# ScalarE's eight copies into the accumulators: each placed at most one square behind the end of its down unit

## The chip, the cores and the metric

The kernel runs on the 8 cores of one Trainium2 chip. The cores do the same work on different tokens and do not talk to each other, so there is one program and eight spans. The metric is device time in microseconds (us) of the slowest core. The engines of a core are TensorE (PE; its weight loads are PEld), VectorE (DVE), ScalarE (ACT), GpSimd (POOL) and SyncE (SP). Each runs its own queue in order and waits on semaphores for the others. In this kernel POOL and SP are the queues that issue the transfers.

## The reference

The input is x of shape (4, 2048, 2048). One layer is computed, with a state-space block and then a gated feed-forward block, each between two normalisations:

```python
x = x + _layernorm(_L0_attn_ref(_layernorm(x), ...))     # normalise, project to 96, conv of 3, silu,
                                                         # selective scan over 16 states, project to 2048, + residual
x = x + _layernorm(_L0_ffn_ref(_layernorm(x), ...))

def _mlp(x, gw, uw, dw):
    g = x @ gw.T
    u = x @ uw.T
    return g * jax.nn.sigmoid(g) * u @ dw.T
shared = _mlp(x, sh_gate, sh_up, sh_down)                # 2048 -> 8192 -> 2048
routed = _mlp(x, r_gate, r_up, r_down) * comb_w[:, None] # 2048 -> 1024 -> 2048; comb_w: top 2 of 8 logits
```

## The kernel before

A core owns 1024 tokens, as 8 tiles of 128 (`tt` 0 to 7); tiles 0 to 3 are group 0, tiles 4 to 7 group 1. The state-space block runs first, and most of the time after it is the feed-forward block: 10 passes over slabs of the hidden dimension. A pass has gate and up products (which give `s_h`) and then down products, which multiply `s_h` with the down weights `s_wdbuf` and are added into the accumulators `s_facc` in SBUF.

The order on each engine is written out by hand, one function for each engine (`pe_program`, `act_program`, `dve_program`, `pool_program`, `sp_program`); no planner moves anything.

The change lies where pass 0 meets the end of the state-space block. Group 0 is ready early, and its pass 0 is run while group 1 is still being finished. Its eight **down units** are numbered here 0 to 7 (`dn(0, v // 2, v % 2)`); a unit is 16 products of 512 columns (L677) in two halves of 8. Between the halves and behind them PE does the work of group 1:

- `out_half(tt, c2)` (L595): half a tile of the state-space block's output, 1024 of 2048 columns, in two products. DVE reads it in `m_half` (L1440), which counts `v_mr`. The next half waits for that count.
- `turn(tt)` (L608): 16 transposes of the normalised tile `s_zt`. ACT copies the result to `s_z4T` in `turned` (L1040), which counts `a_zT`. A turn of tile 5 and later waits for the `turned` before it, and for its own `z_of`.

PE's order from the middle of unit 3 on is: unit 3's second half, unit 4's first half, `out_half(6,1)`, unit 4's second half, `turn(4)`, unit 5's first half, `out_half(7,0)`, its second half, unit 6's first half, `out_half(7,1)`, its second half, `turn(5)`, all of unit 7, the gate half of pass 1's first unit (L631), `turn(6)`, the up half, the gate half of the next unit, `turn(7)`.

The results of units sit in PSUM in two slots, so a unit waits until the unit two before it is read. For the eight down units ACT reads them: `d_copy(c4, pr)` (L1048) copies 1024 columns from PSUM to `s_facc`. **Copy i** below is the one of unit i, so `d_copy(1, 0)` is copy 2 and `d_copy(3, 0)` is copy 6. Each copy counts `v_ev`. Unit 4 waits for copy 2, unit 5 for copy 3, unit 6 for copy 4, unit 7 for copy 5, the first gate unit of pass 1 for copy 6 and the second for copy 7.

The same ACT queue holds group 1's statistics. For each tile there are two squares of half a tile, `sq3` (L1008), whose sums DVE's `v3` (its last instruction is L1452) needs; `r3` (L1020, L1022), a reciprocal root from that; DVE's `x2` (L1457), the new residual; the square of the whole tile, `sq4` (L1016); DVE's `v4` (L1466); `r4` (L1026, L1028, L1030); and DVE's `z_of` (L1473), the normalised tile that `turn` takes. DVE's order at this place is: `v3(5)`, `z_of(4)`, `x2(5)`, `m_half(6,1)`, `v4(5)`, `m_half(7,0)`, `v3(6)`, `z_of(5)`, `x2(6)`, `m_half(7,1)`, `v4(6)`, `v3(7)`, `z_of(6)`, `x2(7)`, `v4(7)`, `z_of(7)`.

Two transfers matter. POOL issues the down weights of units 6 and 7 (L1853) when unit 1 is done. SP issues the load of the last tile of the input, into buffer `s_xtB` (L1986), behind `x2(4)`; `m_half(7,0)` waits for it.

Of the kernel before, what the change touches and what calls it, by code (L numbers as in the profile page):

```python
# [103 lines left out]
def build_program():  # L104
# [159 lines left out]
    def mr(tt):  # L264
        return mrA[tt] if tt < 4 else mrB[tt - 4]

    def col(name_i, tt):
        return gs_col[:, 8 * name_i + tt:8 * name_i + tt + 1]
# [121 lines left out]
    def u_dn(p, c4, pr):  # L390
        return base(p) + len(gu_order(p)) + dn_order(p).index((c4, pr))
# [25 lines left out]
    def q_of(n):  # L417
        return n % 2 if n < 18 else n - 18 if n < 22 else n % 4
# [481 lines left out]
    def act_program(e):  # L900
# [100 lines left out]
        def sq3(tt, c2):  # L1001
            i = 2 * tt + c2
            e.wait_ge(v_mr, i + 1)
            if i:
                e.wait_ge(a_q3, i)
            if tt:
                e.wait_ge(a_q4, tt if c2 else tt - 1)
            e.activation(junk[:, 0:1024], mr(tt)[:, 1024 * c2:1024 * c2 + 1024], AF.Square,  # L1008
                         accum_out=col(C_Q3B if c2 else C_Q3, tt)).then_inc(a_q3, 1)

        def sq4(tt):
            e.wait_ge(v_x2, tt + 1)
            e.wait_ge(a_q3, 2 * tt + 3 if tt != 7 and tt != 3 else 2 * tt + 2)
            if tt:
                e.wait_ge(a_q4, tt)
            e.activation(junk[:], mr(tt)[:], AF.Square, accum_out=col(C_Q4, tt)).then_inc(a_q4, 1)  # L1016

        def r3(tt):
            e.wait_ge(v_v3, tt + 1)
            e.activation(col(C_V, tt), col(C_SQ, tt), AF.Ln, scale=INV_D, bias=EPS).then_inc(a_r3, 1)  # L1020
            e.wait_ge(a_r3, 2 * tt + 1)
            e.activation(col(C_R3, tt), col(C_V, tt), AF.Exp, scale=-0.5).then_inc(a_r3, 1)  # L1022

        def r4(tt):
            e.wait_ge(v_v4, tt + 1)
            e.activation(col(C_DD, tt), col(C_EX, tt), AF.Ln, scale=INV_D, bias=EPS).then_inc(a_r4, 1)  # L1026
            e.wait_ge(a_r4, 2 * tt + 1)
            e.activation(col(C_R4, tt), col(C_DD, tt), AF.Exp, scale=-0.5).then_inc(a_r4, 1)  # L1028
            e.wait_ge(a_r4, 2 * tt + 2)
            e.activation(col(C_B4, tt), col(C_NS4, tt), AF.Copy, scale=col(C_R4, tt)).then_inc(a_b4, 1)  # L1030

        def turned(tt):
            g = tt // 4
            e.wait_ge(p_zT, tt + 1)
            if tt == 0:
                e.wait_ge(p_sq, 16)
            elif tt == 4:
                e.wait_ge(p_y, 24)
                e.wait_ge(v_xs, 48)
            e.activation(z4T[g].rearrange("p (k t) -> p k t", t=512)[:, :, 128 * (tt % 4):128 * (tt % 4) + 128],  # L1040
                         slotT[1 if g == 0 else 3].rearrange("p (k t) -> p k t", t=128),
                         AF.Copy).then_inc(a_zT, 1)

        def d_copy(c4, pr):
            n = u_dn(0, c4, pr)
            e.wait_ge(p_un, n + 1)
            e.wait_ge(v_ev, n)
            e.activation(facc[0].rearrange("p (t x) -> p t x", x=2048)[:, 2 * pr:2 * pr + 2, 512 * c4:512 * c4 + 512],  # L1048
                         slot[q_of(n)].rearrange("p (t x) -> p t x", x=512), AF.Copy).then_inc(v_ev, 1)
# [155 lines left out]
        d_copy(0, 1)  # L1205
        sq3(5, 0)
        sq4(4)
        sq3(5, 1)
        r4(4)
        r3(5)  # L1210
        d_copy(1, 0)
        sq3(6, 0)
        sq4(5)
        d_copy(1, 1)
        sq3(6, 1)
        r4(5)
        r3(6)
        d_copy(2, 0)
        sq3(7, 0)
        turned(4)  # L1220
        sq4(6)
        d_copy(2, 1)
        sq3(7, 1)
        r4(6)
        r3(7)
        turned(5)
        d_copy(3, 0)
        d_copy(3, 1)
        sq4(7)
        r4(7)  # L1230
# [776 lines left out]
    with nc.Block() as block:  # L2007
        @block.sync
        def _(e):
            sp_program(e)  # L2010

        @block.gpsimd
        def _(e):
            pool_program(e)

        @block.tensor
        def _(e):
            pe_program(e)

        @block.vector  # L2020
        def _(e):
            dve_program(e)

        @block.scalar
        def _(e):
            act_program(e)
# [27 lines left out]
```

## Time and profile before

| | us |
|---|---|
| median of 3 runs | 1613.91 (1612.73 to 1613.99) |
| the profiled execution, its own time | 1615.1 |
| span of its slowest core (core 3) | 1613.6 |
| spans of all cores | 1609.5 to 1613.6 |
| PE busy | 1529.4 (95%) |
| DVE busy | 824.5 (51%) |
| ACT busy | 405.6 (25%) |
| POOL busy | 124.4 (8%) |

A busy time is the sum over an engine's instructions. PE's products are pipelined and their ends are modelled: a group of 8 is shown as 1.89 us, but the next group starts 1.73 us after it. Spans between starts are therefore what the prediction adds up.

### The profile page before, as it was taken

To read this page: it belongs to the slowest core of one execution; us is meant where nothing else is said; L and a number is where in the kernel's file an instruction comes from. 1 tells how busy PE (TensorE), PEld (TensorE's weight loads), DVE (VectorE), ACT (ScalarE), POOL (GpSimd) and SP (SyncE) were. 2 spreads that over 40 slices of the span, in tenths; PEclk is the share of its full clock that TensorE was granted. 3 is DMA by queue.
4 is the path that set the end of the run, shared out by engine and by line. 5 is a ranking of instruction groups with operands and counts; after the bars stand their busy time and mean duration, and the time that the engine had idled before them with its cause. 6 is when DMAs were issued, how large, how long until landed. Compare 5 with 4: busy or idle time off the path is not lost.

```text
span 1613.6 us, 21084 instructions; the slowest of 8 cores (1609.5 to 1613.6 us)
## 1 busy us (share of the span) xinstructions
PE 1529.4 (95%) x7100; PEld 692.7 (43%) x7100; DVE 824.5 (51%) x1156; ACT 405.6 (25%) x647; POOL 124.4 (8%) x200
## 2 busy tenths in 40 slices
PE   4685998999999999999999999999999999999996
PEld 2233433544444444444444444444444444444442
DVE  5877686465345434543553214553455355435556
ACT  1657645512022102210220001220121022102245
POOL 3160141000000000000000000000000000000000
PEclk9687999999999999999999999999999999999998
DMA  8965596455344444544444587544444444434464
GB/s 146 196 132 171 110 162 139 105 98 95 72 82 91 79 79 80 98 84 78 79 85 91 99 152 126 98 82 79 79 89 95 79 79 79 95 73 90 83 236 182
DMA packets 27078, 171.41 MB, mean 106 GB/s; under 512 B 4768, under 2 KB 4896, under 8 KB 7648
## 3 DMA queue, kind: packets, MB, share of 16 engines
q0 software_dynamic: 20512, 135.01, 46.0%
q1 hardware_dynamic: 6464, 35.05, 5.9%
q8 instruction: 62, 1.02, 0.3%
q14 instruction: 40, 0.33, 0.1%
HBM read 288.28 MB, written 16.78 MB: 189 GB/s over the span
## 4 chain that ended last, share of the span: by engine, by line
PE 87%; DMA 4%; DVE 3%; issue 3%; ACT 2%; POOL 0%; DVEq 0%; ACTq 0%; SPq 0%; POOLq 0%
PE big L702 46%; PE big L677 27%; PE big L631 7%; PE big L695 3%; DMA s_xcb<-xTc 3%; DVE s_xs L1410 1%; PE big L575 1%; DVE s_dBu L1397 1%; DMA s_o<-ones 1%; PE big L481 0%; PE big L595 0%; PE big L492 0%; ACT s_junk L1016 0%; PE big L608 0%; PE big L472 0%
## 5 line engine op out<-in xcount | busy, mean ns | idle before, releaser
L677 PE MATMUL big<-s_wdbuf,s_h 128*128 128x512 bf16 x2048 | 447.7, 380 | 5.6 <-ACT s_facc L1048 5.6
L677 PEld LDWEIGHTS big<-s_wdbuf,s_h 128*128 128x128 bf16 x2048 | 200.7, 98 | 250.1 <-issue 10.8
L702 PE MATMUL big<-s_xsum,s_gubuf 128*128 128x512 f16 x976 | 230.6, 379 | 0.0
L702 PE MATMUL big<-s_z4T,s_wsum 128*128 128x512 f16 x976 | 230.6, 379 | 0.0
L1517 DVE TENSOR_TENSOR s_facc<-big,s_facc 128x1024 f32<-128x1024 f32 x96 | 117.6, 1225 | 207.1 <-PE big L677 207.1
L702 PE MATMUL big<-s_z4T,s_gubuf 128*128 128x512 f16 x976 | 221.9, 379 | 0.0
L631 PE MATMUL big<-s_z4T,s_gubuf 128*128 128x512 f16 x704 | 161.3, 385 | 3.5 <-ACT s_z4T L1040 2.3
L1271 ACT ACTIVATE s_u<-big 128x512 f32<-128x512 f32 x61 | 36.3, 596 | 459.1 <-PE big L702 459.1
L702 PEld LDWEIGHTS big<-s_xsum,s_gubuf 128*128 128x128 bf16 x976 | 95.5, 98 | 115.1
L702 PEld LDWEIGHTS big<-s_z4T,s_wsum 128*128 128x128 bf16 x976 | 95.5, 98 | 115.1
L702 PEld LDWEIGHTS big<-s_z4T,s_gubuf 128*128 128x128 bf16 x976 | 95.5, 98 | 115.2
L702 PE MATMUL big<-s_xsum,s_wsum 128*128 128x512 f16 x488 | 115.3, 379 | 0.0
L631 PEld LDWEIGHTS big<-s_z4T,s_gubuf 128*128 128x128 bf16 x704 | 68.7, 99 | 91.6 <-issue 15.2
L1850 POOL DMA_DIRECT2D s_gubuf<-Wgu x80 | 42.6, 533 | 836.7 <-PE big L702 672.1
L1597 DVE TENSOR_TENSOR s_u<-big,s_u 128x512 f32<-128x512 f32 x61 | 42.2, 692 | 105.7 <-PE big L702 75.2
L1577 DVE TENSOR_TENSOR s_u<-s_u,big 128x512 f32<-128x512 f32 x61 | 42.0, 688 | 100.8 <-PE big L702 100.8
L1591 DVE TENSOR_TENSOR s_u<-big,s_u 128x512 f32<-128x512 f32 x61 | 42.2, 692 | 80.4 <-PE big L702 80.4
L1279 ACT ACTIVATE s_u<-big 128x512 f32<-128x512 f32 x61 | 36.5, 598 | 170.1 <-PE big L702 170.1
L702 PEld LDWEIGHTS big<-s_xsum,s_wsum 128*128 128x128 bf16 x488 | 47.8, 98 | 57.6
L1247 ACT ACTIVATE s_gs<-s_u 128x512 bf16<-128x512 f32 x61 | 38.5, 631 | 135.0 <-DVE s_u L1577 135.0
L1582 DVE TENSOR_TENSOR s_h<-s_u,s_gs 128x512 bf16<-128x512 f32 x61 | 42.3, 693 | 54.3 <-ACT s_gs L1247 54.3
L1253 ACT ACTIVATE s_gs<-s_u 128x512 bf16<-128x512 f32 x61 | 38.6, 632 | 112.3 <-DVE s_u L1597 112.3
(218 smaller groups left out, 1238.8 us busy)
## 6 DMA issues: line engine op xcount, KB each, us to landing
s_gubuf<-Wgu POOLq DMA_DIRECT2D x80, 1024.0 KB, 8.7
s_wdbuf<-Wdn POOLq DMA_DIRECT2D x40, 1024.0 KB, 8.7
s_xcb<-xTc POOLq DMA_DIRECT2D x16, 512.0 KB, 24.7
s_x2e<-x_stash SPq DMA_DIRECT2D x8, 1024.0 KB, 14.0
out<-s_x2e SPq DMA_DIRECT2D x7, 1024.0 KB, 3.9
x_stash<-s_mrA SPq DMA_DIRECT2D x6, 1024.0 KB, 6.5
s_xtA<-xtok SPq DMA_DIRECT2D x4, 1024.0 KB, 9.8
s_xtB<-xtok SPq DMA_DIRECT2D x4, 1024.0 KB, 7.5
```

Source lines behind the costliest of these rows:

```text
L631: m = e.matmul(slot[q_of(n)][:, 512 * up:512 * up + 512], gubuf[gu_at(L)][:, 2048 * up + 128 * kk:2048 * up + 128 * kk + 128], z4T[g][:, 5 ...
L677: m = e.matmul(slot[q_of(n)][:, 512 * b:512 * b + 512], h_sb[g][:, o:o + 128], wdbuf[wd_at(G)][:, 512 * k:512 * k + 512], start=(k == 0), ...
L695: m = e.matmul(slot[q_of(n)][:, 512 * b:512 * b + 512], h_sb[g][:, o:o + 128], wdbuf[wd_at(4 * (NP - 1) + 2 * c2 + b)][:, 512 * k:512 * k ...
L702: m = e.matmul(bank(s, i)[:, :], w[:, 128 * kk:128 * kk + 128], x[:, 512 * kk:512 * kk + 512], start=(start and kk == 0), stop=(kk == 7), ...
L1247: e.activation(gs_t[0][:], u2_t[:], AF.Silu).then_inc(a_sg, 1)
L1253: e.activation(gs_t[1][:], u3_t[:], AF.Silu).then_inc(a_sg, 1)
L1517: e.tensor_add(f, s, f).then_inc(v_ev, 1)
L1577: e.tensor_sub(u2_t[:], u2_t[:], bank(s, "Y")[:, :]).then_inc(v_cm, 1)
L1582: e.tensor_mul(h_sb[0][:, 512 * k:512 * k + 512], u1_t[s % 2][:], gs_t[0][:]).then_inc(v_h0, 1)
L1591: e.tensor_sub(u1_t[s % 2][:], bank(s, "Z")[:, :], u1_t[s % 2][:]).then_inc(v_cm, 1)
L1597: e.tensor_sub(u3_t[:], bank(s, "Y")[:, :], u3_t[:]).then_inc(v_cm, 1)
L1850: e.dma_start(out=gubuf[gu_at(L)][:], in_=Wgu_h[8 * slab_of(L // 8) + L % 8]).then_inc(d_gu[gu_at(L)], 16)
```

## The change

Only the order of calls in ACT's queue differs, around copies 2 to 7, with `turned(4)` one place earlier as well. No instruction is added or removed, and no wait inside a call is altered; the other four engines' programs are the same.

```diff
         d_copy(0, 1)
         sq3(5, 0)
         sq4(4)
+        d_copy(1, 0)
         sq3(5, 1)
         r4(4)
         r3(5)
-        d_copy(1, 0)
         sq3(6, 0)
+        d_copy(1, 1)
         sq4(5)
-        d_copy(1, 1)
+        d_copy(2, 0)
         sq3(6, 1)
         r4(5)
         r3(6)
-        d_copy(2, 0)
+        turned(4)
+        d_copy(2, 1)
         sq3(7, 0)
-        turned(4)
+        d_copy(3, 0)
         sq4(6)
-        d_copy(2, 1)
         sq3(7, 1)
         r4(6)
         r3(7)
         turned(5)
-        d_copy(3, 0)
         d_copy(3, 1)
         sq4(7)
```

ACT's queue before, from `sq3(5, 1)` to copy 3 (`s_facc` is written by the copies, `s_mrA` and `s_mrB` are the tiles that are squared):

```order
L1008 ACTIVATE s_junk,s_cols<-s_mrA_113 128x1024
L1026 ACTIVATE s_cols<-s_cols 128x1
L1028 ACTIVATE s_cols<-s_cols 128x1
L1030 ACTIVATE s_cols<-s_cols 128x1
L1020 ACTIVATE s_cols<-s_cols 128x1
L1022 ACTIVATE s_cols<-s_cols 128x1
L1048 ACTIVATE s_facc_68<-big 128x2x512
L1008 ACTIVATE s_junk,s_cols<-s_mrB_137 128x1024
L1016 ACTIVATE s_junk,s_cols<-s_mrA_113 128x2048
L1048 ACTIVATE s_facc_68<-big 128x2x512
```

The same place now:

```order
L1048 ACTIVATE s_facc_68<-big 128x2x512
L1008 ACTIVATE s_junk,s_cols<-s_mrA_113 128x1024
L1026 ACTIVATE s_cols<-s_cols 128x1
L1028 ACTIVATE s_cols<-s_cols 128x1
L1030 ACTIVATE s_cols<-s_cols 128x1
L1020 ACTIVATE s_cols<-s_cols 128x1
L1022 ACTIVATE s_cols<-s_cols 128x1
L1008 ACTIVATE s_junk,s_cols<-s_mrB_137 128x1024
L1048 ACTIVATE s_facc_68<-big 128x2x512
```

Copy 2 stood behind `sq3(5, 1)`, `r4(4)` and `r3(5)`, and stands ahead of all three; copy 3 stood behind `sq4(5)`, and now directly behind `sq3(6, 0)`.

ACT's queue before, from copy 4 to copy 5 and the square behind it (`s_z4T` is written by `turned`):

```order
L1048 ACTIVATE s_facc_68<-big 128x2x512
L1008 ACTIVATE s_junk,s_cols<-s_mrB_138 128x1024
L1040 ACTIVATE s_z4T_53<-big 128x16x128
L1016 ACTIVATE s_junk,s_cols<-s_mrB_137 128x2048
L1048 ACTIVATE s_facc_68<-big 128x2x512
L1008 ACTIVATE s_junk,s_cols<-s_mrB_138 128x1024
```

The same place now, from the end of `r3(6)`:

```order
L1022 ACTIVATE s_cols<-s_cols 128x1
L1040 ACTIVATE s_z4T_53<-big 128x16x128
L1048 ACTIVATE s_facc_68<-big 128x2x512
L1008 ACTIVATE s_junk,s_cols<-s_mrB_138 128x1024
L1048 ACTIVATE s_facc_68<-big 128x2x512
L1016 ACTIVATE s_junk,s_cols<-s_mrB_137 128x2048
L1008 ACTIVATE s_junk,s_cols<-s_mrB_138 128x1024
```

The two copies here are 5 and 6. Copy 4 has gone ahead of `sq3(6, 1)`, and `turned(4)` leads; copy 5 stands before `sq3(7, 0)` and copy 6 behind it, both ahead of `sq4(6)`.

## Rows read from the trace of the kernel before

**Rows 1.** Busy time by stretch: start:end, us, each engine, clock, DMA share, GB/s.
```profile
301.00:1598.00 1297.00, 1297.00 (x6118) 589.48 (x6116) 603.68 (x847) 233.96 (x377) 53.84 (x102) 1.00 0.47 94
```
**Rows 2.** Order of time, TensorE: start us, us, line, operation, count [idle before <-releaser].
```profile
261.01 1.89 PE L677 MATMUL big<-s_wdbuf,s_h 128*128 128x512 bf16 x8
265.21 2.80 PE L677 MATMUL big<-s_wdbuf,s_h 128*128 128x512 bf16 x8 [2.31 <-ACT s_facc L1048]
267.81 1.06 PE L595 MATMUL big<-s_outTb,s_ybf 96*128 96x512 bf16 x2
268.66 2.28 PE L677 MATMUL big<-s_wdbuf,s_h 128*128 128x512 bf16 x8
270.78 1.06 PE L608 MATMUL big<-s_identb,s_zt 128*128 128x128 f16 x16
271.67 1.89 PE L677 MATMUL big<-s_wdbuf,s_h 128*128 128x512 bf16 x8
273.40 0.60 PE L595 MATMUL big<-s_outTb,s_ybf 96*128 96x512 bf16 x2
273.83 1.89 PE L677 MATMUL big<-s_wdbuf,s_h 128*128 128x512 bf16 x8
278.32 1.89 PE L677 MATMUL big<-s_wdbuf,s_h 128*128 128x512 bf16 x8 [2.59 <-ACT s_facc L1048]
...
283.93 3.61 PE L677 MATMUL big<-s_wdbuf,s_h 128*128 128x512 bf16 x16 [0.67 <-ACT s_facc L1048]
288.71 3.61 PE L631 MATMUL big<-s_z4T,s_gubuf 128*128 128x512 f16 x16 [1.17 <-ACT s_facc L1048]
```
**Rows 3.** Order of time, ScalarE.
```profile
260.98 1.06 ACT L1008 ACTIVATE s_junk<-s_mrA 128x1024 bf16<-128x1024 f32 x1
...
263.94 1.02 ACT L1048 ACTIVATE s_facc<-big 128x1024 f32<-128x1024 f32 x1
...
267.18 1.91 ACT L1016 ACTIVATE s_junk<-s_mrA 128x2048 bf16<-128x2048 f32 x1 [1.18 <-DVE s_mrA L1457]
...
269.09 1.00 ACT L1048 ACTIVATE s_facc<-big 128x1024 f32<-128x1024 f32 x1
...
282.66 1.02 ACT L1048 ACTIVATE s_facc<-big 128x1024 f32<-128x1024 f32 x1
283.56 1.06 ACT L1008 ACTIVATE s_junk<-s_mrB 128x1024 bf16<-128x1024 f32 x1
...
285.40 0.19 ACT L1020 ACTIVATE s_cols<-s_cols 128x1 f32<-128x1 f32 x1
...
285.79 1.86 ACT L1040 ACTIVATE s_z4T<-big 128x2048 f16<-128x2048 f16 x1
287.55 2.14 ACT L1048 ACTIVATE s_facc<-big 128x1024 f32<-128x1024 f32 x2
```
**Rows 4.** Order of time, VectorE.
```profile
263.36 1.35 DVE L1473 TENSOR_SCALAR s_zt<-s_mrA,s_cols 128x2048 f16<-128x2048 f32 x1
264.62 2.35 DVE L1457 SCALAR_TENSOR_TENSOR s_mrA<-s_mrA,s_cols,s_xtB 128x2048 f32<-128x2048 f32 x1
...
274.10 1.28 DVE L1440 SCALAR_TENSOR_TENSOR s_mrB<-s_xtB,s_cols,big 128x1024 f32<-128x1024 f32 x1 [3.38 <-PE big L595]
```
**Rows 5.** Busy time by stretch: first the slowest core, then core 4.
```profile
265.00:271.00 6.00, 5.79 (x22) 2.40 (x23) 3.63 (x7) 4.45 (x6) 0.00 (x0) 0.72 0.94 225
...
272.00:283.00 11.00, 8.41 (x44) 3.82 (x43) 7.07 (x17) 8.73 (x16) 1.38 (x1) 0.84 1.01 236
```
**Rows 6.** Order of time, the issues on GpSimd's and SyncE's queues.
```profile
255.67 0.59 POOL L1853 DMA_DIRECT2D s_wdbuf<-Wdn  x1 [11.46 <-PE big L677]
...
258.76 0.33 SPq L1986 DMA_DIRECT2D s_xtB<-xtok  x1
```
**Rows 7.** Transfers issued from 250 to 262 us: size, median us to landing.
```profile
s_wdbuf<-Wdn POOLq DMA_DIRECT2D x1, 1024.0 KB, 13.3
s_xtB<-xtok SPq DMA_DIRECT2D x1, 1024.0 KB, 12.2
```

## The prediction

> **What bounds the kernel now.** I read the busy time by stretch first. From 301 to 1598 us TensorE is busy for all of the 1297 us at a granted clock of 1.00 [rows 1]: whatever the other engines do there, PE sets the time, and a microsecond that PE saves ahead of 301 us is a microsecond off the end, as long as what the later stages wait for comes earlier too. So the question is what PE does in the stretch of the diff, from unit 3's second half on, and I read PE in order of time there [rows 2]. The reader is to look at the starts and at the brackets. Four times PE stands idle, and each time ScalarE's copy into `s_facc` (L1048) is named as what ended it.
>
> The whole gap between starts, beyond what the work itself takes, is what counts. Undisturbed, a half unit takes 1.73 us from start to start (271.67 to 273.40), an `out_half` 0.43 (273.40 to 273.83), a turn 0.89 (270.78 to 271.67) [rows 2]. With these:
>
> - unit 4 could start at 261.01 + 1.73 = 262.74 and starts at 265.21: 2.47 us, for copy 2;
> - unit 6 could start at 273.83 + 1.73 = 275.56 and starts at 278.32: 2.76 us, for copy 4;
> - unit 7 could start at 278.32 + 1.73 + 0.43 + 1.73 + 0.89 = 283.10 and starts at 283.93: 0.83 us, for copy 5;
> - the first gate unit could start at 283.93 + 3.46 = 287.39 and starts at 288.71: 1.32 us, for copy 6.
>
> Together 7.38 us [rows 2]. The names are trustworthy: copy 2 starts at 263.94 and lasts 1.02 [rows 3], and unit 4 starts 0.25 us behind its end. It was not late for its data: unit 2 was over before 261 us. It stood behind a square and two small groups, the second of which waited for DVE.
>
> There is a second loss. Behind the gap at 265.21 the same work takes longer from start to start: 2.60 for a half unit instead of 1.73, 0.85 for an `out_half` instead of 0.43, and 2.12 for the next half: 0.87 + 0.42 + 0.39 = 1.68 us [rows 2]. The granted clock from 265 to 271 is 0.72 on this core, so part of that stretch ran at 1.2 GHz and the rest at 2.4. On core 4 it dips later, to 0.84 over 272 to 283 [rows 5], the stretch of units 5 to 7. The dip isn't tied to one kind of work, and both places lie among the gaps, so I put it down to PE's pauses.
>
> **What the change does, step by step.** Nothing is added or removed; six copies and one `turned` move in ACT's queue. I walk the new order with the old spacings: 0.92 for a copy and 1.84 for a half square with the three small `r4` behind it, 0.39 for `r3`, 1.76 for `turned`, 1.91 for a whole square (267.18 to 269.09) [rows 3]; for a half square alone I take its 1.06.
>
> Copy 2 takes the place of `sq3(5,1)` at 260.98 [rows 3], ends at 262.0 and releases unit 4 at 262.25, before PE is there at 262.74. The 2.47 go. Then `sq3(5,1)` runs at 261.9, `r3(5)` at 263.75, `sq3(6,0)` at 264.15, and copy 3 at 265.2, ending at 266.2; unit 5 is due at 267.5 (unit 4's first half to 264.47, `out_half(6,1)`, second half to 266.63, `turn(4)`), so it doesn't wait.
>
> The price is on the statistics. `z_of(4)` started at 263.36 [rows 4]; with `r4(4)` one copy later it starts at about 264.0, and the `x2(5)` behind it, 1.26 us on and 2.35 long [rows 4], ends at 267.6. `turn(4)` wants the tile at 266.6, and z is done by 265.4. `sq4(5)` follows at 267.8, copy 4 at 269.7, ending at 270.75 and releasing unit 6 at 271.0. Unit 6 is due at 267.52 + 1.73 + 0.43 + 1.73 = 271.41. So the 2.76 go, with 0.4 to spare. `m_half(6,1)` ends at 268.9, 0.35 ahead of the `out_half(7,0)` at 269.25.
>
> What is late next is a transfer. `m_half(7,0)` could start at about 270.3, but its input tile is issued at 258.76 [rows 6] and lands 12.2 us later [rows 7], at 270.96. It was hidden before, since that instruction started at 274.10 [rows 4]. Copy 4 of before started at 278.32 - 0.25 - 1.02 = 277.05, and `r3(6)` ahead of it at 276.6, 2.5 us behind the start of `m_half(7,0)`. So now `r3(6)` comes at 273.5, `turned(4)` at 273.9, ending at 275.75, and copy 5 at 275.65, ending at 276.7. PE is ready for `turn(5)` at 271.41 + 1.73 + 0.43 + 1.73 = 275.30 and gets it at 275.95; unit 7, due at 276.84, starts at 276.95. So the 0.83 of before go and about 0.75 come back, at the turn.
>
> From there ACT runs without a break: half square 276.6, copy 6 at 277.6, `sq4(6)` 278.5, half square and `r4(6)` 280.45, `r3(7)` 282.3, `turned(5)` 282.7, ending at 284.5. The first gate unit is due at 276.95 + 3.46 = 280.4, and copy 6 ended at 278.65: the 1.32 go. But `turn(6)` is due at 283.85 and needs `turned(5)`: it starts at 284.7, a new wait of 0.85. Before, it had none, since its PE position came at 292 us. `turn(7)` is due at 284.7 + 0.89 + 3.46 + 3.46 = 292.5. The last `z_of` ends by my walk at about 291.1 and `turned(6)` at 291.4, so it just passes. The activations of pass 1's first units come after that and are wanted at 297 us.
>
> The down weights of units 6 and 7 are issued at 255.67 [rows 6] and land 13.3 us later [rows 7], at 269.0; they are wanted at 271.4. They stay hidden by 2.4.
>
> The slow products: with gaps of 0.65, 0.1 and 0.85 in place of 2.47, 2.76, 0.83 and 1.32, I take all of the 1.68 as gained. The ends are 1.68 (the clock stays up) and 0 (it falls once anyhow). The nearest row for the value is the gap of 0.67 ahead of unit 7, behind which the 16 products take 3.61 [rows 2], full speed.
>
> Here a rule of the Trainium skill speaks against me. "TensorE: Matmul & The Clock Gate", in "HAM oscillation — how this bites in real kernels", ties the fall of the clock to pauses, and by it a pause as short as these need not cost any; the fall would then belong to the thin work of the whole stretch since the scan and could come again. By the page the sum would be the one without the 1.68.
>
> **The sum.** 7.38 + 1.68 - 0.75 - 0.85 = 7.46, so 7.5 us. The profiled execution takes 1615.1, its span 1613.6; it would take 1607.6, with a span of 1606.1. The median of the runs is 1613.91, 1.2 below the profiled time, and gives 1613.9 - 7.5 = 1606.4.
>
> **Rivals.**
> - *The clock falls all the same.* For it: core 4 slows in another part of the stretch than core 3 [rows 5], so the fall is not tied to one gap. Against: both cores fall inside this stretch with its gaps, and none falls in the 1297 us after it. Gain 7.38 - 1.6 = 5.8, time 1608.1.
> - *ACT's and DVE's chain becomes the bound.* Copies 2 to 6 each go ahead of a step of the chain from square to normalised tile: 5 x 0.92 = 4.6 us on it. I count 1.6 of that at PE because the rest fits in slack; but the slack is 0.35 at `out_half(7,0)`, 0.4 at copy 4 and 1 at `turn(7)`. If all 4.6 reach PE the gain is 9.06 - 4.6 = 4.5 and the time 1609.4. For it: ACT has no idle time from 275.6 to 284.5. Against: `turn(7)` sees the sum of the delays and passes.
> - *A hidden wait stands just behind the copies*, so that the change doesn't do what it says: the down weights. Unit 6 is now due at 271.4; if they landed 5 us behind that, 2.5 of the gain would be left, time 1611.4. They land at 269.0 [rows 6, 7], so little speaks for it.
> - *Slower than before: the load of the last input tile.* It lands while weights and the stash of `x2` share the queues, and in the new order the chain from `m_half(7,0)` has no slack, so each microsecond of a later landing is one at PE. It has to land 7.5 us later than 270.96 to eat the gain, and 10.7 later, at 281.7, to make the kernel slower by 0.2%; with a landing at 283 the time is 1618.5. The issue isn't moved and nothing new shares the rings before it lands; against it stands that 22.9 us of landing are needed where 12.2 are seen [rows 7].
>
> **How the numbers follow.** The forecast has 0.66; the clock that falls 0.18; the chain 0.09; the hidden wait 0.04; the late load 0.03. About 0.2% of the time, 3.2 us, is what a measurement tells from no change. The forecast, the clock rival and most of the chain's lie beyond it: 0.92 faster. The hidden wait and the chain's far end give 0.05 the same, the late load 0.03 slower. The low end of the range is a run in which neither turn waits (9.06 off, 1604.8) less some scatter, 1604.3. The high end takes in the clock rival and the chain's 1609.4: 1609.5.
>
> **What would show it.** In the new trace: no idle time of PE named for L1048, or under 0.3 us in all; the `PE <- ACT` waits of 0.5 to 1 us now at `turn(5)` and `turn(6)` (L608); half units 1.73 apart throughout, clock 1.00 from 261 to 284; `m_half(7,0)` starting at the landing of the load, near 271; PE's gate unit of pass 1 starting at 280.4 in place of 288.7; 301 to the end unchanged but for the shift. The prediction is wrong if `turn(7)` waits, if `out_half` waits for `v_mr`, or if the products behind the scan slow down in another place.

## The result

The changed kernel takes 1607.6 us in the median of six runs, against 1613.95 for the kernel before. The ratio is 0.9959, with a 95% interval of 0.9945 to 0.9974: 0.26% to 0.55% faster. Two of the six runs had one die at a lower clock for most of their length; the ratios, and the medians from here on, are those of the undisturbed runs, which are 1607.0 for four runs of the changed kernel and 1613.9 for five of the one before. Five more runs in a later comparison gave a median of 1606.1 against 1613.7, ratio 0.9958 (0.9945 to 0.9971). The forecast was 1606.4, with a range of 1604.3 to 1609.5.

First the head of the new page, with the line of the down units' products. It is core 4 that is slowest now:

```profile
span 1604.6 us, 21084 instructions; the slowest of 8 cores (1598.9 to 1604.6 us)
PE 1528.0 (95%) x7100; PEld 693.2 (43%) x7100; DVE 824.7 (51%) x1156; ACT 404.4 (25%) x647; POOL 123.6 (8%) x200
...
L677 PE MATMUL big<-s_wdbuf,s_h 128*128 128x512 bf16 x2048 | 446.3, 380 | 0.0
```

The span is 9.0 us shorter than before, the profiled execution's own time is 1606.1, also 9.0 less. That is more than the median shows, because the cores enter the changed stretch at different times from run to run: the first `out_half` started at 250.2 us on the slowest core before, and at 247.6 on the slowest one now, and nothing that was changed lies ahead of it. The idle time ahead of L677, which was 2.31 + 2.59 + 0.67 before [rows 2], is 0.0.

For the work of the change itself I therefore use a length that starts and ends at PE's own instructions: from the start of `out_half(4,0)`, the first product at L595 in this place, to the start of `turn(7)`, the last one at L608. I call it **the stretch**. On the slowest core before it was 49.75 us (250.21 to 299.96). Here is PE in order of time in the changed kernel, core 4 (start us, us; it answers to [rows 2]):

```profile
247.59 1.02 PE L595 MATMUL big<-s_outTb,s_ybf 96*128 96x512 bf16 x4 [1.28 <-DVE s_ybf L1421]
...
258.39 3.62 PE L677 MATMUL big<-s_wdbuf,s_h 128*128 128x512 bf16 x16
261.84 0.60 PE L595 MATMUL big<-s_outTb,s_ybf 96*128 96x512 bf16 x2
262.28 1.89 PE L677 MATMUL big<-s_wdbuf,s_h 128*128 128x512 bf16 x8
264.00 1.06 PE L608 MATMUL big<-s_identb,s_zt 128*128 128x128 f16 x16
...
266.62 0.60 PE L595 MATMUL big<-s_outTb,s_ybf 96*128 96x512 bf16 x2
267.06 3.62 PE L677 MATMUL big<-s_wdbuf,s_h 128*128 128x512 bf16 x16
270.58 0.59 PE L595 MATMUL big<-s_outTb,s_ybf 96*128 96x512 bf16 x2
...
273.88 1.05 PE L608 MATMUL big<-s_identb,s_zt 128*128 128x128 f16 x16 [0.98 <-ACT s_z4T L1040]
274.90 3.61 PE L677 MATMUL big<-s_wdbuf,s_h 128*128 128x512 bf16 x16
278.35 3.62 PE L631 MATMUL big<-s_z4T,s_gubuf 128*128 128x512 f16 x16
282.81 1.05 PE L608 MATMUL big<-s_identb,s_zt 128*128 128x128 f16 x16 [0.84 <-ACT s_z4T L1040]
283.69 7.07 PE L631 MATMUL big<-s_z4T,s_gubuf 128*128 128x512 f16 x32
290.60 1.06 PE L608 MATMUL big<-s_identb,s_zt 128*128 128x128 f16 x16
```

The reader is to see that no bracket names L1048 any more. The second half of unit 3 and the first of unit 4 are one group of 16 products at 258.39; unit 5's second half and unit 6's first one are one at 267.06. Two brackets are new, both at L608, the turns: 0.98 and 0.84 us, for `turned` (L1040). The stretch is 290.60 - 247.59 = 43.01 us.

What the stretch loses, the whole keeps: from the start of `turn(7)` to the end of the core's span it is 1313.5 to 1314.8 us over the eight cores before and 1312.2 to 1314.6 now.

ScalarE at the same place (it answers to [rows 3]):

```profile
256.27 1.91 ACT L1016 ACTIVATE s_junk<-s_mrA 128x2048 bf16<-128x2048 f32 x1 [0.67 <-DVE s_mrA L1457]
...
258.18 1.00 ACT L1048 ACTIVATE s_facc<-big 128x1024 f32<-128x1024 f32 x1
...
262.43 1.00 ACT L1048 ACTIVATE s_facc<-big 128x1024 f32<-128x1024 f32 x1
264.99 1.91 ACT L1016 ACTIVATE s_junk<-s_mrA 128x2048 bf16<-128x2048 f32 x1 [1.55 <-DVE s_mrA L1457]
...
266.89 1.01 ACT L1048 ACTIVATE s_facc<-big 128x1024 f32<-128x1024 f32 x1
...
271.37 0.20 ACT L1020 ACTIVATE s_cols<-s_cols 128x1 f32<-128x1 f32 x1 [1.57 <-DVE s_cols L1452]
...
271.86 1.88 ACT L1040 ACTIVATE s_z4T<-big 128x2048 f16<-128x2048 f16 x1
273.63 1.02 ACT L1048 ACTIVATE s_facc<-big 128x1024 f32<-128x1024 f32 x1
...
280.80 1.86 ACT L1040 ACTIVATE s_z4T<-big 128x2048 f16<-128x2048 f16 x1
```

And the chain on VectorE that `r3(6)` at 271.37 waits for in the end:

```profile
267.09 0.22 DVE L1466 SCALAR_TENSOR_TENSOR s_cols<-s_cols 128x1 f32<-128x1 f32 x1 [0.97 <-ACT s_junk L1016]
269.14 1.28 DVE L1440 SCALAR_TENSOR_TENSOR s_mrB<-s_xtB,s_cols,big 128x1024 f32<-128x1024 f32 x1 [1.83 <-DMA s_xtB<-xtok]
```

`m_half(7,0)` is ready behind the small instruction at 267.09 and waits 1.83 us for the last input tile. ACT then waits 1.57 for it, and `turned(4)` at 271.86 stands behind that, although the transposes it reads were over by 265.1.

The granted clock of the new stretch, and the long run of products behind it (they answer to [rows 5] and [rows 1]):

```profile
258.00:291.00 33.00, 31.18 (x185) 15.36 (x184) 20.18 (x37) 27.16 (x48) 1.58 (x3) 1.00 1.01 217
291.00:1589.00 1298.00, 1298.00 (x6131) 590.22 (x6129) 605.33 (x849) 235.35 (x381) 53.82 (x102) 1.00 0.47 95
```

It is 1.00 in both. No core shows a slow product in this stretch, where all eight did before. Over the eight cores of this run the stretch is 41.3 us on four and 42.8, 43.0, 43.3 and 43.6 on the others; before it was 49.7 on seven and 48.4 on core 4.

### The profile page after: what moved, and what is told of

It is laid out like the page before. It is cut to its first block, busy times and chain, and to the rows that moved or that the text cites. A ratio compares the mean times of both kernels' runs of the same rounds, so it can differ in the third digit from the quotient of the medians.

```text
span 1604.6 us, 21084 instructions; the slowest of 8 cores (1598.9 to 1604.6 us)
## 1 busy us (share of the span) xinstructions
PE 1528.0 (95%) x7100; PEld 693.2 (43%) x7100; DVE 824.7 (51%) x1156; ACT 404.4 (25%) x647; POOL 123.6 (8%) x200
## 4 chain that ended last, share of the span: by engine, by line
PE 88%; DVE 4%; issue 4%; ACT 2%; DMA 1%; POOL 0%; DVEq 0%; ACTq 0%; SPq 0%; POOLq 0%
PE big L702 46%; PE big L677 26%; PE big L631 7%; PE big L695 3%; PE big L575 1%; DVE s_xs L1410 1%; DVE s_dBu L1397 1%; PE big L481 1%; PE big L472 1%; DMA s_xtB<-xtok 1%; PE big L492 1%; DMA s_o<-ones 1%; ACT s_junk L1016 0%; PE big L553 0%; PE big L595 0%
## 5 line engine op out<-in xcount | busy, mean ns | idle before, releaser
L677 PE MATMUL big<-s_wdbuf,s_h 128*128 128x512 bf16 x2048 | 446.3, 380 | 0.0
L677 PEld LDWEIGHTS big<-s_wdbuf,s_h 128*128 128x128 bf16 x2048 | 200.6, 98 | 243.0 <-issue 2.6
L631 PEld LDWEIGHTS big<-s_z4T,s_gubuf 128*128 128x128 bf16 x704 | 68.7, 99 | 90.4 <-issue 13.9
L1597 DVE TENSOR_TENSOR s_u<-big,s_u 128x512 f32<-128x512 f32 x61 | 42.2, 692 | 105.7 <-PE big L702 75.2
L1591 DVE TENSOR_TENSOR s_u<-big,s_u 128x512 f32<-128x512 f32 x61 | 42.2, 692 | 80.4 <-PE big L702 80.4
L702 PEld LDWEIGHTS big<-s_xsum,s_wsum 128*128 128x128 bf16 x488 | 47.8, 98 | 57.6
L1582 DVE TENSOR_TENSOR s_h<-s_u,s_gs 128x512 bf16<-128x512 f32 x61 | 42.2, 693 | 54.3 <-ACT s_gs L1247 54.3
## 6 DMA issues: line engine op xcount, KB each, us to landing
s_x2e<-x_stash SPq DMA_DIRECT2D x8, 1024.0 KB, 13.9
```

The source lines that it names most:

```text
L631: m = e.matmul(slot[q_of(n)][:, 512 * up:512 * up + 512], gubuf[gu_at(L)][:, 2048 * up + 128 * kk:2048 * up + 128 * kk + 128], z4T[g][:, 5 ...
L677: m = e.matmul(slot[q_of(n)][:, 512 * b:512 * b + 512], h_sb[g][:, o:o + 128], wdbuf[wd_at(G)][:, 512 * k:512 * k + 512], start=(k == 0), ...
L702: m = e.matmul(bank(s, i)[:, :], w[:, 128 * kk:128 * kk + 128], x[:, 512 * kk:512 * kk + 512], start=(start and kk == 0), stop=(kk == 7), ...
L1582: e.tensor_mul(h_sb[0][:, 512 * k:512 * k + 512], u1_t[s % 2][:], gs_t[0][:]).then_inc(v_h0, 1)
L1591: e.tensor_sub(u1_t[s % 2][:], bank(s, "Z")[:, :], u1_t[s % 2][:]).then_inc(v_cm, 1)
L1597: e.tensor_sub(u3_t[:], bank(s, "Y")[:, :], u3_t[:]).then_inc(v_cm, 1)
```

## The experiments

Each kernel's stretch was read on all eight cores, with the time from issue to landing of the last input tile (L1986, "the load" below), since this turned out to split the cores in two kinds. Differences of one or two microseconds in the whole time are within what a single run scatters, so the verdicts rest on the stretch. "Slow products" are groups of PE that take longer than 1.89 us for 8 products of 512 columns, or 1.06 in place of 0.60 for the pair at L595.

| kernel | stretch, us, over 8 cores | the load lands, us |
|---|---|---|
| before | 48.4, seven at 49.7 | 8.4 to 12.8 |
| after | four at 41.3, 42.8 to 43.6 | 8.7 to 13.4 |
| e7, after again | four at 41.3, 43.2 to 45.5 | 8.4 to 15.4 |
| e1, copy 2 alone | 48.8 to 51.0 | 8.1 to 14.9 |
| e8, copies 2 and 3 | 45.6 to 47.8 | 9.0 to 12.9 |
| e2, copy 2 put back | 45.3 on six, 43.7 on two | 8.4 to 12.0 |
| e6, copy 4 put back | 43.5 on three, 45.1 on two, 46.9 to 47.6 on three | 8.7 to 13.7 |
| e3, store later | 41.3 on five, 41.5, 41.8, 41.9 | 7.2 to 11.8 |
| e4, `turned(4)` first | 41.3 on five, 42.1, 42.2, 42.4 | 8.7 to 13.7 |
| e5, both | 41.3 on eight | 7.2 to 11.4 |
| e9, both and copy 6 on DVE | 41.1 on six, 41.5, 41.7 | 7.3 to 12.9 |
| e10, e5 and weights later | 41.3 on eight | 7.6 to 10.6 |

### Copy 2 alone

```diff
         sq4(4)
+        d_copy(1, 0)
         sq3(5, 1)
         r4(4)
         r3(5)
-        d_copy(1, 0)
         sq3(6, 0)
```

> The kernel before, with copy 2 alone moved to its new place (ahead of the square of tile 5's second half). Measured from the start of the first output product (out_half(4,0)) to the start of turn(7), which was 49.7 us on seven cores before and 41.3 to 43.6 after. Theory A (each gap ahead of a down unit belongs to its own copy, and the slow products follow whichever gap is there): the gap of 2.3 us ahead of unit 4 is gone on every core, unit 6's gap stays (2.6, perhaps larger, since the statistics behind copy 2 come 0.65 us later while PE arrives earlier), and about 1.7 us of slow products still appear on some cores, now behind unit 6's gap. Theory B (the slow products belong to unit 4's gap alone): they vanish on every core. Theory C (the chain of ACT and DVE sets the time and the gap only moves): unit 6's gap grows by what unit 4's loses, 2.5 us, and the stretch stays at 49.7. Under A the stretch is 47 to 49; under B about 46.

It took 1614.0 us against 1613.6 for the kernel before, one run each: no gain is seen. PE on core 0:

```profile
264.06 1.06 PE L608 MATMUL big<-s_identb,s_zt 128*128 128x128 f16 x16
268.20 1.89 PE L677 MATMUL big<-s_wdbuf,s_h 128*128 128x512 bf16 x8 [3.08 <-ACT s_facc L1048]
...
270.36 1.89 PE L677 MATMUL big<-s_wdbuf,s_h 128*128 128x512 bf16 x8
274.86 1.89 PE L677 MATMUL big<-s_wdbuf,s_h 128*128 128x512 bf16 x8 [2.61 <-ACT s_facc L1048]
```

Unit 4's gap is gone on every core, and unit 5 at 268.20, which had waited on one core only and for 0.19 us, now waits 3.08 us for copy 3. ACT shows why:

```profile
258.23 1.00 ACT L1048 ACTIVATE s_facc<-big 128x1024 f32<-128x1024 f32 x1
...
265.04 1.91 ACT L1016 ACTIVATE s_junk<-s_mrA 128x2048 bf16<-128x2048 f32 x1 [2.46 <-DVE s_mrA L1457]
...
266.95 1.00 ACT L1048 ACTIVATE s_facc<-big 128x1024 f32<-128x1024 f32 x1
```

Copy 3 stands behind `sq4(5)` at 265.04, which itself waited 2.46 us for DVE's `x2(5)`. So theory C is nearest, but it had named the wrong unit: the gap moves to unit 5, and unit 6's stays at 2.6. With copy 3 in its old place, what copy 2 gives is taken at the next unit. The slow products appeared on two cores only, behind unit 5's gap, and those have the longest stretches (50.5 and 51.0 against 48.8 to 48.9 on five others). They are not tied to unit 4, which is against theory B. Where they stay away the stretch is 0.9 us shorter than before, less than the 1.68 that they cost there, so the move by itself gains nothing. The other six cores passed the pause of 3.1 to 3.3 us with products at full speed.

### Copies 2 and 3

The edit of e1, and copy 3 ahead of `sq4(5)`:

```diff
         sq3(6, 0)
+        d_copy(1, 1)
         sq4(5)
-        d_copy(1, 1)
```

> The kernel before with copies 2 and 3 in their new places and all else as before. Copy 2 alone left the stretch at 48.8 to 51 because unit 5 then waited 3.1 us for copy 3 behind the whole square. With both, units 4 and 5 don't wait, unit 6 waits 3.3 us or more for copy 4, and units 7 and the first gate unit wait 0.7 and 1.2 as before: the stretch is 46 to 47 us without slow products, 47.5 to 48.5 with them. If it stays above 48.8 on all cores, the order of ACT's work behind unit 6 sets the time and my sum of separate gaps is wrong in kind.

Units 4 and 5 wait on no core. On three cores with a load of 9.0 to 11.0 us and full clock the stretch is 45.6, and the gaps ahead of unit 6, unit 7 and the first gate unit are 2.61, 0.67 to 0.88 and 1.17: the old sizes. So the two copies together take 4.1 us from the 49.7. In the kernel before, 2.47 and 1.68 of its length were unit 4's gap and the slow products behind it, 4.15 together. The slow products came back on four cores, behind unit 6's gap: cores 5 and 6, and cores 0 and 7, whose eight products behind gaps of 4.47 and 4.04 us take 3.54 and 3.21. On core 6, with an early load, they cost little: its gap is 2.61, its stretch 45.75, and what they take is given back by the waits behind them (none at unit 7, 0.45 at the first gate unit). The expected 3.3 us ahead of unit 6 was too much for an early load (2.6), and so were the 46 to 47 us; where the load was late the gap is 2.9 to 4.5. The run took 1611.2 us.

### Copy 2 put back, in the changed kernel

```diff
         sq4(4)
-        d_copy(1, 0)
         sq3(5, 1)
         r4(4)
         r3(5)
+        d_copy(1, 0)
         sq3(6, 0)
```

> The changed kernel with copy 2 alone put back behind r3(5). Theory A: the gap of 2.3 us ahead of unit 4 is back on every core, with slow products behind it on most (1.7 us), and the other three gaps stay away or are small; the stretch from out_half(4,0) to turn(7) is 45 to 47 us. Theory C (chain): the gap is back but the stretch hardly grows, because the later waits at the turns go: 42 to 43.6. Theory B as A, with slow products on all cores.

Theory A. The gap of 2.31 is back on all eight cores. On six the products behind it are slow, and their stretch is 45.3; on two they are not, and it is 43.7, less than theory A had. The whole took 1609.8 us. On core 0:

```profile
263.57 2.65 PE L677 MATMUL big<-s_wdbuf,s_h 128*128 128x512 bf16 x8 [2.31 <-ACT s_facc L1048]
266.01 1.06 PE L595 MATMUL big<-s_outTb,s_ybf 96*128 96x512 bf16 x2
266.86 2.44 PE L677 MATMUL big<-s_wdbuf,s_h 128*128 128x512 bf16 x8
269.14 1.06 PE L608 MATMUL big<-s_identb,s_zt 128*128 128x128 f16 x16
270.03 1.89 PE L677 MATMUL big<-s_wdbuf,s_h 128*128 128x512 bf16 x8
```

The output product at 266.01 takes 1.06 instead of 0.60, and the halves around it 2.65 and 2.44 instead of 1.89. The stretch differs by 1.68 us between the two kinds of core (45.34 and 43.66), and this is the price of one fall of the clock here, with everything else the same. The granted clock from 263.5 to 269.5 us is 0.72 on core 0; on core 2, one of the two, it is 1.00 from 261 to 267.

### Copy 4 put back, in the changed kernel

```diff
-        d_copy(2, 0)
         sq3(6, 1)
         r4(5)
         r3(6)
+        d_copy(2, 0)
         turned(4)
```

> The changed kernel with copy 4 alone put back behind r3(6). If gaps add, unit 6 waits about 3.3 us (its old 2.6 and the 0.7 to 1.6 by which PE is there earlier), and the stretch is 44.5 to 46. On the slow products: if a single pause of 3 us is enough for TensorE's clock to fall, some cores show 1.06 instead of 0.60 us for an output product behind it and 1.7 us more in the stretch; if the fall needs something that goes before unit 4, none does. I expect it on two or more of the eight cores.

A lone pause is enough, on some cores. The run took 1609.1 us. On the five cores with a landing of up to 11.0 us the gap ahead of unit 6 is 2.6 us; two of them show slow products behind it and a stretch of 45.14, three don't and have 43.46. Core 1 is one of the two, core 3 one of the three:

```profile
269.67 2.99 PE L677 MATMUL big<-s_wdbuf,s_h 128*128 128x512 bf16 x8 [2.61 <-ACT s_facc L1048]
272.46 1.06 PE L595 MATMUL big<-s_outTb,s_ybf 96*128 96x512 bf16 x2
273.31 2.09 PE L677 MATMUL big<-s_wdbuf,s_h 128*128 128x512 bf16 x8
```

```profile
271.00 1.89 PE L677 MATMUL big<-s_wdbuf,s_h 128*128 128x512 bf16 x8 [2.62 <-ACT s_facc L1048]
272.72 0.60 PE L595 MATMUL big<-s_outTb,s_ybf 96*128 96x512 bf16 x2
273.15 1.89 PE L677 MATMUL big<-s_wdbuf,s_h 128*128 128x512 bf16 x8
```

The pause is the same to 0.01 us (2.61 and 2.62) and what follows is not: 2.99 and 1.06 on core 1, 1.89 and 0.60 on core 3. The granted clock from 269.6 to 276 us is 0.73 on core 1 and 1.00 on core 3. Where the load is late the gap is 4.4 to 5.3, since copy 4 then stands behind the chain of `m_half(7,0)`, and all three of these cores show slow products behind it (3.19 to 3.56 for eight). The expected 3.3 us was between the two kinds and met on no core.

The order of e6 differs from that of e8 only by copies 5 and 6 and `turned(4)`, which are in their new places here. On the cores with an early load and full speed the stretch is 43.46 us here and 45.60 there: those three moves give 2.14. The gaps ahead of unit 7 and the first gate unit were 0.83 + 1.32 = 2.15.

### The store of tile 4 behind the landing of the load

```diff
             if tt == 4:
                 e.dma_start(out=xtB[0][:], in_=xtok[7]).then_inc(d_xtB[0], 16)
+                continue
+            if tt == 5:
+                e.wait_ge(d_xtB[0], 32)
+                e.dma_start(out=x2_st[4], in_=mrB[0][:]).then_inc(d_x2s[0], 16)
```

> The changed kernel with the store of tile 4's x2 issued only after the load of the last input tile has landed, so that this load shares the rings with the down weights alone. Theory L (the load is late on half of the cores because the store shares its time): it lands in 9.5 us or less on every core, no wait at out_half(7,1) or turn(5) is left, turn(6) waits 0.48, and the stretch is 41.3 us on all eight. Theory M (it is late for another reason, the down weights or the other cores' traffic): four cores still take 12.6 to 13.4 us and the stretch stays 42.8 to 43.6 there.

In between. The load lands in 7.2 to 11.8 us, 9.8 in the mean, against 10.9 in the changed kernel; no core waits at `turn(5)` for more than 0.2 us. But on three cores it still takes 11.3 to 11.8, so the store is a part of the lateness and not all of it. The time of this kernel (1619.4 us in its profiled run) says nothing of the edit: two cores reached the stretch only at 261 us, and nothing that differs lies ahead of it.

### `turned(4)` ahead of `r3(6)`

```diff
         r4(5)
-        r3(6)
         turned(4)
+        r3(6)
         d_copy(2, 1)
```

> The changed kernel with turned(4) ahead of r3(6), in ACT's idle time of 1.6 us while the last input tile is awaited. Theory A: on the cores with a late load turn(5) no longer waits for turned(4) (0.8 to 1.0 us), turn(6) waits about 0.7, and the stretch falls from 42.8 to 43.6 to about 41.5 to 42; on the cores with an early load r3(6) comes later by up to 1.7 us, x2(6) and sq4(6) with it, and turn(6) waits longer: 41.3 becomes 41.5 to 42.5. The rival: the chain through x2(6) decides on all cores and nothing is gained anywhere, 43 us or more.

With a late load `turn(5)` no longer waits: the cores whose load lands at 13.4 to 13.7 have 42.1 to 42.4, where the changed kernel had 43.3 to 43.6 for 13.1 to 13.4, a gain somewhat smaller than expected. Core 1, with 12.1, has 41.28. The early cores did not get slower, as I had feared, but stayed at 41.28. What is left on the late ones is `out_half(7,1)`, which waits 0.45 to 0.74 us for DVE, behind the load itself. The run took 1606.3 us.

### The changed kernel again, and the three edits together

> The changed kernel again, as the measure for its neighbours on the same chip. The stretch from out_half(4,0) to turn(7) follows from the landing of the last input tile on each core: 41.33 us where it lands within 11.2 us of its issue, and 41.33 + (landing - 11.2) beyond that, since the chain behind m_half(7,0) has no slack. The time is 6.5 to 7.5 us under the kernel before.

The time, 1606.1 us, is 7.6 below the kernel before, just beyond what was expected. The expected rule for the stretch held on all cores: for landings of 13.0, 13.3, 13.9 and 15.4 us it gives 43.13, 43.43, 44.03 and 45.53, and 43.19, 43.44, 44.07 and 45.54 were measured. The last one is luck in part: on core 1 that sum holds slow products, which no working of mine had there, and they took the time in which `turn(5)` would have waited. Core 1 has the longest landing of all, and its PE shows what the wait became:

```profile
274.49 0.59 PE L595 MATMUL big<-s_outTb,s_ybf 96*128 96x512 bf16 x2 [2.44 <-DVE s_mrB L1440]
274.92 3.38 PE L677 MATMUL big<-s_wdbuf,s_h 128*128 128x512 bf16 x8
278.10 1.29 PE L608 MATMUL big<-s_identb,s_zt 128*128 128x128 f16 x16
```

This pause belongs to a transfer and not to ScalarE: DVE waited 4.37 us for the load, PE 2.44 for DVE, and behind that eight products take 3.38 us instead of 1.89 (granted clock 0.67 from 274.4 to 279.5 us). The run with this core took 1609.8 us, the other four 1605.5 to 1606.9.

The kernel with all three edits (e3, e4, and copy 6 taken from ACT's queue and made by DVE behind `m_half(7,1)`):

```diff
         m_half(7, 1)
+        n6 = u_dn(0, 3, 0)
+        e.wait_ge(p_un, n6 + 1)
+        e.wait_ge(v_ev, n6)
+        e.tensor_copy(...)       # slot of unit 6 to its columns of facc[0]
         v4(6)
```

> Three edits on top of the changed kernel: turned(4) ahead of r3(6), the store of tile 4's x2 issued after the load of the last input tile has landed, and copy 6 made by DVE behind m_half(7,1), where DVE waited 2.4 us for ACT. If ACT's total work behind r3(6) is what turn(6) waits for, the wait of 0.43 to 0.57 us at turn(6) goes, and the stretch from out_half(4,0) to turn(7) is 40.9 us on cores whose load lands in 11 us or less and 41.0 to 41.5 on the others; a further 0.4 to 2 us off the slowest core against the changed kernel, 1605.5 to 1606.5 in all. The rival: turn(6) then waits for z_of(6) instead, which has the same predecessors, and at most 0.1 us is gained there.

It took 1605.0 us, ratio to the kernel before 0.9946 (0.9930 to 0.9962). The stretch is 41.15 on six cores. So the copy's move brought 0.13 us of the 0.43 that stood at `turn(6)`, nearer to the rival. ACT and DVE on core 0:

```profile
272.40 0.19 ACT L1008 ACTIVATION_READ_ACCUMULATOR s_junk<-s_mrB 128x1 f32 x1
273.26 1.91 ACT L1016 ACTIVATE s_junk<-s_mrB 128x2048 bf16<-128x2048 f32 x1 [0.67 <-DVE s_mrB L1456]
...
277.57 1.86 ACT L1040 ACTIVATE s_z4T<-big 128x2048 f16<-128x2048 f16 x1
```

```profile
270.69 2.35 DVE L1456 SCALAR_TENSOR_TENSOR s_mrB<-s_mrB,s_cols,s_xtB 128x2048 f32<-128x2048 f32 x1 [0.74 <-ACT s_cols L1022]
...
274.24 1.22 DVE L1736 COPY s_facc<-big 128x1024 f32<-128x1024 f32 x1
```

DVE's copy at 274.24 takes 1.22 and fits in, but ACT, freed of its 0.9, now waits 0.67 for `x2(6)` (started at 270.69) before `sq4(6)` at 273.26. The rival had named `z_of(6)`; it is one step earlier in the same chain.

### Both smaller edits, and the load with less beside it

> The changed kernel with turned(4) ahead of r3(6) and the store of tile 4's x2 behind the landing of the last input tile; copy 6 stays on ACT. The stretch is 41.3 us where the load lands in 11.3 us or less, up to 42 elsewhere, against 41.3 to 45.5 of the changed kernel. The time is 1605 to 1606. If DVE's copy 6 was worth more than the 0.13 us that the stretch showed, this is slower than the kernel with it (1605.4); else the two are the same.

The stretch is 41.27 to 41.29 on all eight cores. The time is 1605.4 us, ratio 0.9952 (0.9940 to 0.9963), so the two kernels with and without DVE's copy are the same within their intervals. Against the changed kernel (0.9958 and 0.9959) neither is faster beyond the intervals: the medians of 1605.0 and 1605.4 lie below its 1606.1 and 1607.0, and the stretch shows 2 us less on the late cores, but a part of the time's scatter comes from when the stretch starts, which these edits don't touch.

The last kernel is e5 with the first down weights of pass 1 issued when unit 5 is done, in place of unit 3:

```diff
         e.wait_ge(p_un, last_dn(0, 1) + 1)
-        load_wd(4)
         e.wait_ge(p_un, last_dn(0, 2) + 1)
+        load_wd(4)
         load_wd(5)
```

> The changed kernel with turned(4) ahead of r3(6), the store of tile 4's x2 behind the landing of the last input tile, and pass 1's first down weights loaded only when unit 5 is done: so the load shares the core's rings only with the down weights issued 3 us before it. With the store alone moved, landings were 7.2 to 11.8 us in one kernel and 7.3 to 12.9 in the other, in place of 8.4 to 15.4. If what is left of the lateness is sharing within the core, all eight land in 9 us or less, and the stretch from out_half(4,0) to turn(7) is 41.3 on all. If it comes from outside the core (the other cores' transfers), two or three cores still take 11 to 13 us, and their stretch is 41.4 to 42.2.

The load landed in 7.6 to 10.6 us: above what I expected of sharing within the core (9 or less on all) and below what I expected of outside traffic. The e5 kernel gave 7.2 to 11.4 without this edit. The run took 1604.5 us. What makes the load take 8 us on one core and 10 to 12 on another is therefore open; the store has a share (means over the eight cores of 10.2 to 11.5 us in the eight traces with the early store, 9.1 to 9.8 in the four with the late one).

## Why the prediction was right, and where not

- **Four gaps, 7.38 us, go.** Right for the whole change, in which five copies move, 2 to 6, and not six as the prediction says. But the working gives copy 2 a gain of its own ("the 2.47 go"), and e1 shows that it has none by itself: copy 3 had to move with it, or unit 5 waits 3.1 us. The prediction let copy 3 pass as a step worth nothing, since it looked at it only in the new order. That step was mis-stated, not the sum. The other three gaps are borne out as well: e6 with copy 4 back has 2.1 us more than the changed kernel (43.46 against 41.33) even where no product is slow, in place of the 2.76, since the wait at `turn(6)` goes; copies 5 and 6, with `turned(4)`, give 2.14 between e8 and e6.
- **The slow products, 1.68 us, go.** Right in size (1.68 between the two kinds of core in e2 and in e6) and in cause: they followed PE's pauses to unit 5 (e1), unit 6 (e6, e8) and even a wait for DVE (e7). The size holds where no later wait gives it back, as on seven cores before; on core 4 before, where they stand behind unit 6, the stretch was 48.4 in place of 49.7. The rival that the clock falls all the same did not occur in the changed kernel, except behind the one pause of 2.44 us in e7. The gaps of up to 0.98 us that are left cost no clock. Which core falls is not explained: a pause of 2.3 us cost the clock on six of eight cores in e2, one of 2.6 us on two of five in e6, and one of 3.1 to 3.3 us on two of eight in e1. The rule of the Trainium skill that I had weighed ("TensorE: Matmul & The Clock Gate", in "HAM oscillation — how this bites in real kernels"), by which pauses as short as these need not cost any clock, is not borne out by these counts.
- **The price on the statistics, 0.65 us at `z_of(4)`.** It was 0.43: `z_of(4)` started 13.15 us behind the first `out_half` before (263.36 in [rows 4]), and 13.58 now. Copy 2 starts 1.91 us behind the start of `sq4(4)` (256.27 to 258.18), where I had put it at the place of the square that it displaced, 2.09 behind. Nothing hung on it.
- **What is late next is the load.** Right, and it is the place where the numbers part. I took 12.2 us to the landing; on the slowest core it was 12.8, and over sixteen cores of the changed kernel 8.4 to 15.4. My walk had `turn(7)` at 292.5, a stretch of 42.3, and the rule from e7 gives 42.3 for a landing of 12.2. It was 43.0 with 12.8. From start to start, as the prediction counts, `turn(5)` came 1.14 us after PE was ready (270.58 + 0.43 + 1.73 = 272.74, and 273.88), against 0.65. This is the term of the sum that was sized too small.
- **The new wait at `turn(6)`**: 1.00 us in the same measure (278.35 + 3.46 = 281.81, and 282.81), against 0.85. The brackets of 0.98 and 0.84 are smaller than these, as 2.31 is smaller than 2.47 before.
- **`turn(7)` doesn't wait**: right on every core.
- **`out_half` never waits for `v_mr`**: missed on two cores, 0.45 and 0.19 us, and on three in e7, 0.33, 0.96 and 2.44. I had put 0.35 us of slack at `out_half(7,0)` and none was asked of `out_half(7,1)`, whose input is the result of `m_half(7,0)`. It is the load again.
- **The rivals.** The late load was given 0.03, for its far end alone. As a mechanism it is there on half of the cores, with the slope that was stated, one to one; only 22.9 us of landing never came up. The chain of ACT and DVE was right at one point: at `turn(6)`, where no core is free of a wait of 0.4 to 0.8.
- **The sum.** 7.46 forecast; from core 3 before to core 4 after the stretch lost 6.74, which is the 9.06 of the gaps and the slow products less 2.3 at the turns, where I had 1.60. The medians fell by 6.9, and by 7.6 in e7's comparison.

## What to carry to other kernels

A copy that frees a slot for PE belongs right behind the end of what it copies, and the copy behind it in the chain has to be looked at with it: copy 2 alone handed its gap to unit 5, copies 2 and 3 together gained 4.1 us. When a stall goes, look for the transfer that it had covered, and size it by its spread over all cores, since the slowest core can be one with a late landing (12.8 us in the first trace of the changed kernel, 15.4 in the second). An instruction whose input is long ready, like `turned(4)`, should stand ahead of one that waits, not behind it.

## What the runs showed of the hardware

Two pauses of PE of the same length (2.61 and 2.62 us, e6), in the same place of the same kernel and run, had different consequences: on one core the granted clock fell (0.73 from 269.6 to 276 us) and 1.68 us were lost, on the other it stayed at 1.00. In the six cases with a pause of 3.7 to 5.3 us (e6, e8) slow products followed every time. Such a loss can be told from the product's own duration (1.06 for the pair at L595 in place of 0.60) without any view of the clock.

The time from issue to landing of one transfer of 1 MB, the same in program and issued within some 7 us of each other on eight cores, spread over 8.4 to 15.4 us in e7.
